# RWKV decoder layer: tripled decay-mix rows loaded ready, first steps reordered, g's half before the norm, bonus sums by four 32-column tiles

**Trace summary.** How to read it: one execution, slowest core, us unless ns; L and a number is a source line. 1 busy time by engine, 2 the same in 40 slices (tenths; PEclk the granted TensorE clock), 3 DMA queues, 4 the chain that set the end, 5 groups by cost and what they waited for, 6 DMA issues and landing times.

```text
span 944.4 us, 23407 instructions
## 1 busy us (share of the span) xinstructions
PE 837.3 (89%) x9913; PEld 676.8 (72%) x9930; DVE 760.6 (81%) x1213; ACT 502.4 (53%) x719; POOL 126.6 (13%) x202
## 2 busy tenths in 40 slices
PE   2377699999999999898989899999999977989995
PEld 1276688888888988887878688888888734545552
DVE  4868797979798897987476487789888988989983
ACT  3464365463736456361533354445453365979994
POOL 3000001020101002010100100000000124343431
PEclk9588799999999999999788999999999988999999
DMA  9511101112030200115050222330332322132220
GB/s 221 142 47 56 57 14 62 42 46 69 12 102 14 91 25 36 46 42 185 2 175 6 70 85 93 135 121 28 118 133 90 103 68 68 68 123 79 90 79 33
DMA packets 36968, 72.65 MB, mean 77 GB/s; under 512 B 6466, under 2 KB 7234, under 8 KB 35850
## 3 DMA queue, kind: packets, MB, share of 16 engines
q1 hardware_dynamic: 35754, 68.20, 21.4%
q0 software_dynamic: 1120, 3.10, 1.5%
HBM read 57.66 MB, written 12.58 MB: 74 GB/s over the span
## 4 chain that ended last, share of the span: by engine, by line
PE 51%; DVE 28%; issue 9%; ACT 4%; POOL 4%; DMA 3%; SPq 1%; DVEq 0%; ACTq 0%; POOLq 0%
PE P L62 7%; PE P L64 6%; PE P L63 6%; PE S L2193 5%; PE P L2183 4%; PE S L710 4%; POOL sm L376 3%; DVE rec L1784 2%; DVE E L1778 2%; PE P L638 2%; DVE K L1001 2%; DVE xf L953 2%; DVE R L998 2%; PE S L667 1%; PE P L785 1%
## 5 line engine op out<-in xcount | busy, mean ns | idle before, releaser
L376 POOL TENSOR_TENSOR sm<-sm,mhalf 128x16 f32<-128x16 f32 x8 | 30.6, 3826 | 341.3 <-DVE sm L1050 341.3
L710 PE MATMUL S<-R,K 64*64 64x32 f32 x3072 | 62.5, 229 | 13.9 <-DVE K L1001 7.4
L710 PEld LDWEIGHTS S<-R,K 64*64 64x64 f32 x3072 | 56.1, 144 | 22.3 <-issue 12.3
L2183 PE MATMUL P<-wq,xqT 128*128 128x512 bf16 x240 | 65.0, 392 | 2.5 <-ACT xqT L2112 1.2
L2193 PE MATMUL S<-wq,hqT 128*128 128x512 bf16 x255 | 62.8, 393 | 5.0 <-ACT hqT L2126 5.0
L953 DVE TENSOR_TENSOR xf<-P,xx 128x1024 f32<-128x1024 f32 x40 | 48.9, 1222 | 12.0 <-PE P L638 11.8
L1778 DVE TENSOR_SCALAR E<-S,upper 128x2048 f32<-128x2048 f32 x16 | 37.6, 2350 | 24.3 <-PE S L1626 24.1
L1784 DVE RECIPROCAL rec<-S 128x512 f32<-128x512 f32 x16 | 53.6, 3351 | 3.1 <-PE S L1641 3.0
L1452 ACT ACTIVATE E<-E 128x2048 f32<-128x2048 f32 x16 | 30.6, 1913 | 43.9 <-DVE E L1778 43.8
L998 DVE TENSOR_TENSOR R<-R,D 128x256 f32<-128x256 f32 x96 | 41.7, 434 | 12.4 <-PE S L710 11.9
L960 DVE TENSOR_TENSOR xf<-xf,xnT 128x1024 f32<-128x1024 f32 x40 | 49.0, 1226 | 0.8
(11 more groups left out here) (288 smaller groups left out, 2730.7 us busy)
## 6 DMA issues: line engine op xcount, KB each, us to landing
wch<-in_wff SPq DMA_DIRECT2D x32, 256.0 KB, 3.2
cwch<-in_wff SPq DMA_DIRECT2D x8, 1024.0 KB, 6.7
xt<-in_x SPq DMA_DIRECT2D x8, 512.0 KB, 4.8
y<-in_x SPq DMA_DIRECT2D x8, 512.0 KB, 3.5
out<-y SPq DMA_DIRECT2D x8, 512.0 KB, 3.3
cxt<-out SPq DMA_DIRECT2D x8, 512.0 KB, 4.2
ct<-in_ctx SPq DMA_DIRECT2D x8, 512.0 KB, 5.3
cxr<-out SPq DMA_DIRECT2D x8, 512.0 KB, 6.8
```

What stands on the lines that cost most here:

```text
L376: pool.tensor_tensor(sm[:, 2, :], sm[:, 1, :], mhalf[:, 0:2 * H], ALU.pow).then_inc(y_rstd, 1)
L710: mm = pe.matmul(ps[half_rows(side), par, b, k, :], K[head_rows(par), r % 2, at:at + HALF], right_tokens(par, g, side, i), start=True, sto ...
L2183: pe.matmul(Hp[:, cols], xqT[t % 2][:, k, :], w1q[:, k, cols], start=k == 0, stop=False)
```

**Old kernel.**

| | before |
|---|---|
| median of 3 runs (lowest to highest) | 938.38 us (935.85 to 938.78) |
| profiled execution: its own time / its span | 946.25 us / 944.4 us |
| PE busy, share of span | 837.3 us, 89% |
| DVE busy | 760.6 us, 81% |
| ACT busy | 502.4 us, 53% |
| POOL busy | 126.6 us, 13% |
| mean granted TensorE clock | 0.947 |
| PE busy in 0 to 50 us, granted clock | 16.05 us, 0.75 |
| PE busy in 64 to 110 us, granted clock | 27.55 us, 0.75 |
| PE busy in 225 to 279 us, granted clock | 51.19 us, 1.00 |

**Task.**

```python
def attn(x):                     # x: B=16, T=128, C=512 (layer-normed)
    xx = concatenate([zeros_like(x[:, :1]), x[:, :-1]], axis=1) - x
    a = tanh((x + xx * time_maa_x) @ time_maa_w1).reshape(B, T, 5, D)     # D = 32
    mw, mk, mv, mr, mg = einsum('btfd,fdc->fbtc', a, time_maa_w2)
    xw, xk, xv, xr, xg = (x + xx * (maa_n + m_n) for n in "wkvrg")
    r, k, v = xr @ W_r.T, xk @ W_k.T, xv @ W_v.T
    g = silu(xg @ W_g.T)
    w = time_decay + tanh(xw @ time_decay_w1) @ time_decay_w2
    decay = exp(-exp(w))
    # per head of 64: S_t = decay_t * S_{t-1} + k_t v_t^T
    #                 y_t = r_t (S_{t-1} + u * k_t v_t^T)    u = time_faaaa, "bonus"
    y = wkv6(r, k, v, decay, u)
    y = groupnorm_per_head(y) * ln_gamma + ln_beta
    return (y * g) @ W_o.T
x = x + attn(layernorm(x)); x = x + xattn(layernorm(x), ctx); x = x + ffn(layernorm(x))
```

**Patch.** The mix matrix arrives from the host with its 98 rows already replicated, in three DMAs that stand behind `maa` and `w1`; ScalarE rounds it straight into `w2s` and VectorE subtracts in place in rows 64 to 96. The loads of the k and r weights wait for it. The first steps have another order on every engine: all of k's projection of pair 0 ahead of the turn of the next pair, the centering of v's weight ahead of the stack's low rows, the splits of k, v and o at other places, and the clearing of A moves from VectorE to GpSimd. In every step, the high and low half of g's input come ahead of the norm's scaling (ScalarE) and of `mix(p, 4)` (VectorE). The bonus sums are made by four matmuls, with 32 columns of `usel` stationary and 256 columns of PY moving, into four 32-row groups of one PSUM tile, copied by ScalarE and turned back by two matmuls against columns of the identity. The second level's predicated copy keeps its natural order of axes.

```diff
-    usel = sb("usel", [P, NC, 2])
+    usel = sb("usel", [P, NC, XD])
@@ -226 +228 @@
     z = y[:, :, :].rearrange("p b c -> p (b c)").rearrange("p (k t) -> p k t", k=NC)
-    w2_pieces = ((PY[:, :, :].rearrange("p k t -> p (k t)"), half["v"][0], half["r"][0], 0, 2),
-                 (y[:, :, :].rearrange("p b c -> p (b c)"), half["v"][1], half["r"][1], 2, 4),
-                 (S[:, :, :].rearrange("p k t -> p (k t)"), half["g"][0], half["g"][1], 4, 5))
+    w2_pieces = ((PY[:, :, :].rearrange("p k t -> p (k t)"), 0, 2),
+                 (y[:, :, :].rearrange("p b c -> p (b c)"), 2, 4),
+                 (S[:, :, :].rearrange("p k t -> p (k t)"), 4, 5))
     stage = {"k": A_flat, "r": K_flat, "v": A_flat, "g": raw_g[:, :, :].rearrange("p k c -> p (k c)"), "o": A_flat}
@@ -292 +294 @@
         sp.dma_start(ident[:, :], a["ident"]).then_inc(ident_in, 16)
-        for raw, _, _, j0, j1 in w2_pieces:
-            piece = raw[0:D_MIX, 0:C * (j1 - j0)].rearrange("d (j c) -> d j c", c=C)
-            sp.dma_start(piece, a["w2"].rearrange("(j d) c -> d j c", d=D_MIX)[:, j0:j1, :]).then_inc(w2_in, 16)
-            sp.dma_start(raw[D_MIX:D_MIX + 1, 0:C * (j1 - j0)].rearrange("d (j c) -> d j c", c=C),
-                         a["maar"].rearrange("(d j) c -> d j c", d=1)[:, j0:j1, :]).then_inc(w2_in, 16)
         sp.dma_start(maa[:, :], a["maa"]).then_inc(cload, 16)
         sp.dma_start(w1[:, :, :], a["w1"].rearrange("(k p) f -> p k f", p=P)).then_inc(cload, 16)
+        for raw, j0, j1 in w2_pieces:
+            sp.dma_start(raw[0:MIX_ROWS, 0:C * (j1 - j0)].rearrange("d (j c) -> d j c", c=C), a["w2"][:, j0:j1, :]).then_inc(w2_in, 16)
         sp.dma_start(wd1[:, :, :], a["wd1"].rearrange("(k p) f -> p k f", p=P)).then_inc(cload_late, 16)
@@ -347 +346 @@
                 load_part(p, 1)
-                load_part(p, 2)
             if q == 0:
...
                 sp.dma_start(chunks(stage["o"]), weights_v["o"]).then_inc(wload["o"], 16)
+            if p is not None:
+                load_part(p, 2)
             if r is not None:
@@ -367 +367 @@
-        for n in "kr":
-            pool.dma_start(chunks(stage[n]), weights_v[n]).then_inc(wload[n], 16)
-
         def step(n, p, q, r):
...
                 pool.tensor_tensor(sm[:, 2, :], sm[:, 1, :], mhalf[:, 0:2 * H], ALU.pow).then_inc(y_rstd, 1)
-            if p == 0:
-                for i, (_, high, _, j0, j1) in enumerate(w2_pieces):
-                    pool.wait_ge(w2_hi, i + 1)
-                    rows = high[0:D_MIX, :, :].rearrange("d k t -> d (k t)")[:, 0:C * (j1 - j0)]
-                    for at in (0, D_MIX):
-                        pool.dma_start(w2s[at:at + D_MIX, j0:j1, :].rearrange("d j c -> d (j c)"), rows).then_inc(w2_stacked, 16)
-                    pool.dma_start(w2s[3 * D_MIX + 1:MIX_ROWS, j0:j1, :].rearrange("d j c -> d (j c)"),
-                                   high[D_MIX:D_MIX + 1, :, :].rearrange("d k t -> d (k t)")[:, 0:C * (j1 - j0)]).then_inc(w2_stacked, 16)
-                for i, (_, _, low, j0, j1) in enumerate(w2_pieces):
-                    pool.wait_ge(w2_lo, i + 1)
-                    pool.dma_start(w2s[2 * D_MIX:3 * D_MIX + 1, j0:j1, :].rearrange("d j c -> d (j c)"),
-                                   low[0:D_MIX + 1, :, :].rearrange("d k t -> d (k t)")[:, 0:C * (j1 - j0)]).then_inc(w2_stacked, 16)
             if n is not None:
...
                 pool.tensor_tensor(rsf[:, :], vef[:, :], mhalf[:, 0:2], ALU.pow).then_inc(rstd, 1)
+            if n == 0:
+                pool.wait_ge(w2_in, 3 * 16)
+                for w in "kr":
+                    pool.dma_start(chunks(stage[w]), weights_v[w]).then_inc(wload[w], 16)
+            if q == 0:
+                pool.wait_ge(wsplit_lo, 5)
+                pool.memset(A_flat, 0.0).then_inc(zeroed, 1)
             if last_projections(p, q):
@@ -472 +464 @@
             f, s_, t_ = p is not None, q is not None, r is not None
+            if t_:
+                act.wait_ge(bonus_turned, r + 1)
+                act.activation(turned_bonus[:, :], X0[:, C:C + 2 * T], ACT.Copy).then_inc(bonus_out, 1)
             if s_:
@@ -489 +484 @@
                 if first:
-                    for i, (raw, high, _, j0, j1) in enumerate(w2_pieces):
-                        act.wait_ge(w2_in, 6 * 16)
-                        act.activation(high[0:D_MIX + 1, :, :].rearrange("d k t -> d (k t)")[:, 0:C * (j1 - j0)],
-                                       raw[0:D_MIX + 1, 0:C * (j1 - j0)], ACT.Copy).then_inc(w2_hi, 1)
+                    act.wait_ge(w2_in, 3 * 16)
+                    for raw, j0, j1 in w2_pieces:
+                        act.activation(w2s[:, j0:j1, :].rearrange("d j c -> d (j c)"), raw[0:MIX_ROWS, 0:C * (j1 - j0)], ACT.Copy).then_inc(w2_hi, 1)
                     split_weight("k")
@@ -561 +555 @@
                 act.activation(D[:, 0:2 * NC * T], D[:, 0:2 * NC * T], ACT.Exp, scale=-1.0).then_inc(decay_ready, 1)
+            if q == 0:
+                split_weight("o")
             if s_:
@@ -591 +587 @@
             if f:
+                hi(p, 3)
                 abs_sum(p, 2)
-            if q == 0:
-                split_weight("o")
             if n is not None:
...
             if f:
-                hi(p, 3)
                 abs_sum(p, 3)
@@ -620 +614 @@
                 if p == 0:
-                    pe.wait_ge(w2_stacked, 12 * 16)
+                    pe.wait_ge(w2_lo, 3)
                     pe.wait_ge(ones_ready, 1)
@@ -686 +680 @@
                 pe.wait_ge(r_ready, r + 1)
-            if i == 1:
+            if i == 0:
+                pe.wait_ge(ew_ready, NC * (r + 1))
+                if r > 0:
+                    pe.wait_ge(A_wide, 4 * r)
+            elif i == 1:
                 if r > 0:
                     pe.wait_ge(x1_ready, r)
-            elif i > 1:
+            else:
                 pe.wait_ge(A_part, 5 * r + i - 1)
@@ -717 +715 @@
                 pe.wait_ge(rk_ready, r + 1)
-                pe.wait_ge(ew_ready, NC * (r + 1))
-                if r > 0:
-                    pe.wait_ge(A_wide, 4 * r)
-                for b in range(2):
-                    for k in range(NC):
-                        mm = pe.matmul(dg.rearrange("p (a b k) -> p b k a", a=2, b=2)[:, b, k, :], PY[:, k, T * b:T * b + T], usel[:, k, :],
-                                       start=True, stop=True)
-                mm.then_inc(bonus_done, 1)
+                pe.wait_ge(g_ready, r + 1)
+                for k in range(NC):
+                    mm = pe.matmul(X0[XD * k:XD * k + XD, C:C + 2 * T], usel[:, k, :], PY[:, k, :], start=True, stop=True)
+                mm.then_inc(bonus_turned, 1)
+            def first_k():
+                if q == 0:
+                    pe.wait_ge(wsplit_lo, 1)
+                else:
+                    pe.wait_ge(g_ready, q)
+                pe.wait_ge(lo_ready, 4 * q + 1)
+                pe.wait_ge(mix_ready, 5 * q + 3)
+                channel_major("k", X0, 0)
+
+            if q == 0:
+                first_k()
+                channel_major("k", X0, 1)
+                channel_major("k", X0, 2)
+                channel_major("k", X0, 3).then_inc(k_done, 1)
             if f:
@@ -733 +741 @@
                 mm.then_inc(xn_turned, 1)
-            if s_:
-                if q == 0:
-                    pe.wait_ge(wsplit_lo, 1)
-                else:
-                    pe.wait_ge(g_ready, q)
-                pe.wait_ge(lo_ready, 4 * q + 1)
-                pe.wait_ge(mix_ready, 5 * q + 3)
-                channel_major("k", X0, 0)
+            if s_ and q > 0:
+                first_k()
             last = last_levels(q, r)
...
                 level(r, 0)
-            if s_:
+            if s_ and q > 0:
                 channel_major("k", X0, 1)
...
                 x["turn_x"](0)
-            if s_:
+            if t_:
+                pe.wait_ge(bonus_out, r + 1)
+            if s_ and q > 0:
                 channel_major("k", X0, 2)
             if t_:
+                pe.wait_ge(A_part, 5 * r + 1)
+                for b in range(2):
+                    mm = pe.matmul(dg.rearrange("p (a b k) -> p b a k", a=2, b=2)[:, b, :, :], turned_bonus[:, T * b:T * b + T],
+                                   ident[:, :].rearrange("p (k m) -> p m k", m=XD)[:, 0:2, :], start=True, stop=True)
+                mm.then_inc(bonus_done, 1)
                 level(r, 2)
...
                 x["q_chunk"](0, 0)
-            if s_:
+            if s_ and q > 0:
                 channel_major("k", X0, 3).then_inc(k_done, 1)
@@ -976 +985 @@
             mask = wide(masks[:, i, :].rearrange("p (n m) -> p n m", m=m).unsqueeze(1), [P, 4 * NC, HALF // 2 // m, m])
-            if i == 1:
-                out, got, mask = (t.rearrange("p g n m -> p g m n") for t in (out, got, mask))
             dve.copy_predicated(out, mask, got).then_inc(A_part, 1)
@@ -1088 +1095 @@
             if t_:
+                if r == 0:
+                    dve.wait_ge(zeroed, 2)
```

(54 more changed lines are left out.)

**After the run.** The edit saved 2.9% of the run time.

| | before | changed |
|---|---|---|
| median (lowest to highest), 4 runs each | 938.58 us (935.85 to 940.33) | 911.05 us (908.12 to 914.34) |
| ratio, 95% interval | 1 | 0.971 (0.9669 to 0.9751) |
| profiled execution: its own time / its span | 946.25 / 944.4 us | 910.75 / 908.9 us |
| PE / DVE / ACT busy | 837.3 / 760.6 / 502.4 us | 822.3 / 749.4 / 505.2 us |

The kernel became 27.5 us faster. Four events that both traces have mark stretches: VectorE's subtraction `xx<-xnT` starts the mix of a pair (third pair, eighth pair), GpSimd's last `sm<-sm` ends the last levels, and the end.

The account below looks back on a forecast made before the run. TensorE was taken to bound the steady steps, busy 51.2 of 53.6 us, with neither TensorE nor VectorE full in the first 110 us. From 938.4 us, 19 for the start and 10 for the steps gave 909 us, range 896 to 924.

Parts of the forecast that it names:

- The start: First 110 us: new loads and order were to save 19 us of 22.9 us of TensorE waits.
- TensorE's three long waits: In the start: 6.66 us for twelve DMAs, 7.80 behind centering and v's split, 8.43 behind o's split and clearing A.
- The steady step: Each of 8 steps: TensorE's own work and waits fall about 1.3 us, 10 us in all; 6 with copy slow.
- The bonus: Steady step: four concurrent column tiles and two narrow matmuls take TensorE about 1.0 us instead of 1.7, 0.7 less.
- Taking g's half first: Steady step: removes up to 1.40 us of VectorE idle, so the levels start as early as TensorE then allows.
- The copy: Second level's copy: 2.47 us falls to about 0.7 in natural order, freeing TensorE's 0.88 us wait two levels on.
- The other way: Late k load, serial tiles (+0.6 us a step), slower copy (+1.7): 941 us if start gives 15; slower overall: chance 0.03.

**Why the total was right and its two halves were not.**

The forecast was 909 us, within 896 to 924, as 19 us saved in the first steps (the start) and 10 in the steady steps behind them; measured were 911.05 us where the kernel before took 938.58, ratio 0.971 (0.9669 to 0.9751). The total held by luck: the start gave about 10 us less than forecast, and the steps with levels and their clock about as much more.

**The main cause.** Most of the gain comes from the steps with levels, not from the start. With the new loads and the new order of the first steps alone the kernel took 930.29 us, ratio 0.9918 (0.9882 to 0.9953), 7.3 us under before. The other 2.1% come with the three parts that act in every step: the bonus sums by four column tiles, g's halves first, and the second level's copy in natural order. The traces of these two kernels, both taken within 0.4 us of their medians, differ by 19.9 us in span: 3.1 in the start, up to the third pair's mix (102.4 to 99.4 us), 9.8 in the five full steps (268.6 to 258.9), 6.9 in the last two steps with levels (135.2 to 128.3) and 0.1 behind. No run separates the new loads from the new order of the first steps.

**The start: 19 us forecast, 7 to 10 measured; this is the step that failed.** The prediction added up TensorE's three long waits, 22.9 us, as if each would go with the thing named as its cause, and took off 4. The first, 6.66 us ahead of the first mix, was put down to the twelve DMAs that put the mix matrix together. But ScalarE's last instruction that this mix waits for ended only 3.8 us before it, at 25.78 us, so the DMAs held it by no more than that. With them gone the mix still waited 6.76 us, now for ScalarE, which itself waits 5.68 us for k's weight ahead of the stack, and it starts 3.8 us earlier. The two waits of the second step, 7.80 and 8.43 us, went wholly and down to 1.35, but others of 2.50, 4.20 and 1.98 us stand in their place.

The first 55 us gained nothing: the second pair's mix starts at 55.21 us where it started at 54.28. A load of 256 KB for ScalarE's absolute sum stands in the queue behind v's weight, which waits for VectorE's split of k, and that split was moved back. ScalarE takes its work in order, so k's high half starts at 38.43 us where it started at 36.31, and TensorE's wait ahead of the first pair's last mix grows from 3.87 to 8.08 us, which eats up a wait of 5.18 us behind it that went. With that one load put ahead of v's the wait was 4.25 us and the third pair's mix 4.2 us earlier. That kernel took 910.56 us, ratio 0.97 (0.9649 to 0.9751); its profiled execution was 4.1 us shorter than the changed kernel's, but the intervals of the timed runs are too wide to show 4 us.

**The steady step: 1.3 us forecast, 1.9 measured.** The steps are 53.7 us on average before and 51.8 after. The bonus gave what was forecast, 1.7 to 1.0 us of TensorE. Both of TensorE's waits, 0.45 us ahead of the second level and 0.88 ahead of the fourth, went, and the prediction had counted only part of them: 0.7 + 0.45 + 0.88 is 2.0.

**Taking g's half first was forecast as a help that lets the levels start earlier; without it a good part of the rest is lost.** With it alone undone the kernel took 923.86 us, ratio 0.9898 (0.9858 to 0.9937). VectorE idled its 1.40 us again, and TensorE, with less work of its own, waited 1.38 us for it where it had waited 0.45. A step that nothing else disturbed took 52.84 us, so the new bonus and copy without it gave 0.80 us a step, with it 2.2 (53.64 to 51.47). In two of the five full steps TensorE's clock fell to half behind that wait, and so all five took 268.9 us, nearly the 268.6 of before. TensorE and VectorE share the path through the levels, and less work on one can become a wait for the other.

**The copy: down to 0.7 us forecast, 1.31 measured,** from 2.47. Undone alone it cost 1.1% (917.66 us), with a wait of TensorE of 0.54 us a step and more in the last two. The order of the times is that of the runs of neighbouring elements that it writes: every fourth float 2.47 us, two together 1.31, four together 0.71 (the next level's copy, of the same size). The Trainium skill, page "SBUF — State Buffer", section "Door 1: The DMA port swizzle (why `[64,N]` ≈ `[32,N]`)", states that SBUF has lines of 16 bytes, that each access that goes to a new line pays, and that two accesses to a line are enough for full bandwidth. With four floats to a line the three measured times fall in the order of the first two statements, but pairs, two to a line, took nearly twice the time of fours, so the third does not show here. No run here separates SBUF from PSUM's side of the copy.

**The clock was in no term of the sum.** In the last two steps with levels there is less other work for TensorE: it stands idle 9.5 of 128.3 us there in the changed kernel, and 1.2 of 51.5 in a full step. It falls to half clock behind its waits there: about 14 us at half clock with the three parts undone, 17 with only the old bonus put back (134.4 us at a mean of 0.94), 14 with only the old copy put back (132.6 us at 0.95), and 7 in each of the four kernels that have both new, whose stretch takes 128.2 to 128.5 us. The stretch takes 6.9 us less with the three parts; if each of the two steps is shorter by 2 us, as the full steps are, that makes 4 of these, and the clock the other 3. The Trainium skill, page "TensorE: Matmul & The Clock Gate", section "Terms", puts the penalty at the throttled time times the missing share of the clock; by that 7 us less at half clock are an estimated 3.5 us, which fits the remainder of 3. Putting back the old bonus alone cost 1.5% in all (921.77 us), of which the full steps hold only 2.0 us and this stretch 6.1. Another 4.0 us lie behind the last norm (426.4 us to the end, as in before's trace, where the changed kernel takes 422.4). They arise between 245 and 316 us behind that norm, in parts of the layer that the change does not touch; at both ends of that time (740.9 and 806.9 us, windows of 3 us) the clock is 0.67 and 0.64, where the changed kernel has 1.00 at the same distance from its norm. The kernel with all three parts undone takes 422.5 there with the same old bonus, so the bonus alone does not bring it about; why the clock falls there is open.

**The other way.** The prediction named one way to 941 us: k's late weight in front of ScalarE's copies, the four tiles one after another, and a slower copy. The tiles ran together (0.57 us for what would be 1.9 one after another) and the copy became faster. That k's weight stands in front of the copies was true, and is part of what the start lost.

**The parts don't add.** The three parts on the old start gave 923.71 us, ratio 0.9876 (0.9836 to 0.9916), the new start alone 0.9918; their product is 0.9795, and together they are 0.971, 8 us better, a little more than the intervals leave open. The traces place 5.5 of these in the start. In the old start the new bonus had to wait for g's gating and held up the turn, so that the third pair's mix came 2.4 us later; in the new start, where o's split no longer waits and VectorE no longer clears A ahead of the gating, the three parts gained 3.1 us.

**What to carry to other kernels.**

Where two engines pass work to and fro, undo each part of a change alone before believing a sum: each of the three parts undone cost 1.1% to 1.9%, 4.5% together, where all three are worth 2.1%. Count a wait as gained only after looking at what stands next in every in-order queue behind it, loads included; here one 256 KB load behind a later one made a wait of 8.08 us that was 4.25 with the load moved forward. A wait shrinks only to the end of the second-last thing it waited for: by 3.8 of 6.66 us here. And read the granted clock behind every wait of TensorE that a change removes or makes.

**What the runs showed of the hardware.**

With g's halves put back where they were, behind the norm's scaling and the last mix, the same wait of 1.38 us of TensorE stood in four of the five full steps, and what came behind it differed within one trace: after the one that ended at 319.54 us the clock stayed at 1.00 and the step took 52.84 us, after the one that ended at 263.71 it was 0.50 for about 6 us and the step took 55.83. Windows around the two waits (length, then busy time of PE, PEld, DVE, ACT, POOL, then granted clock, DMA share, GB/s):

```profile
262.00:264.00 2.00, 0.62 (x24) 0.45 (x24) 2.00 (x5) 0.00 (x0) 0.00 (x0) 1.00 0.99 303
...
266.00:268.00 2.00, 2.00 (x12) 2.00 (x10) 2.00 (x6) 0.73 (x2) 0.00 (x0) 0.50 0.03 8
...
318.00:320.00 2.00, 0.62 (x34) 0.49 (x32) 2.00 (x6) 0.00 (x0) 0.00 (x0) 1.00 1.03 307
320.00:322.00 2.00, 2.00 (x57) 1.88 (x50) 2.00 (x6) 0.00 (x0) 0.00 (x0) 1.00 0.65 219
322.00:324.00 2.00, 2.00 (x74) 1.94 (x73) 2.00 (x6) 0.72 (x2) 0.00 (x0) 1.00 0.02 6
```

In the start the granted clock says less. Up to the second pair's mix it was 1.00 with the new loads and the new order of the first steps alone, and 0.75 in the changed kernel, which runs nearly the same work there; yet that mix starts at 55.7 and 55.2 us, and TensorE was busy 23.1 and 22.3 us. So the low clock granted there shows neither in TensorE's busy time nor in the time that the start took.

Four fp32 matmuls of 32 stationary and 256 moving columns into four 32-row groups took 0.57 us until the next row began. Four of 128 stationary columns take 1.89, or 0.47 each:

```profile
217.05 1.89 PE L794 MATMUL P<-xf,w 128*128 128x256 f32 x8
```
